# Four of sixteen S tiles made on VectorE in a graph layer's scatter kernel

## The edit

VectorE makes S of the gathered block, tiles 12 to 15, by one product per chunk, with weights read from the table `w_t`; ScalarE makes tiles 0 to 11. A new semaphore per buffer, `gathered_weighed`, tells TensorE of it, and `find_hits` waits for it too.

```diff
@@ weigh (ScalarE)
                 wait(act, scattered[j], i)
-                for t in range(TILES):
+                for t in range(QUADS * GRP):
                     last = nc.scalar.activation(S[:, j, t, :], hit[:, j, :, t], ACT.Copy, scale=w_now[:, j, t:t + 1])
@@ VectorE
             def find_hits(i, j):
                 wait(dve, S_ready[j], i)
+                wait(dve, gathered_weighed[j], i)
...
+            def weigh_gathered(i, j):
+
+                dve.wait_ge(hit_ready[j], i + 1)
+                wait(dve, scattered[j], i)
+                weights = w_t[:, bass.ds(i * (ROUND * ROWS_PER) + j * ROWS_PER + ROWS_PER - 1, 1), ROW_TILES - GRP:ROW_TILES
+                              ].rearrange("p s t -> p (s t)").unsqueeze(2)
+                tiles = slice(QUADS * GRP, TILES)
+                nc.vector.tensor_tensor(S[:, j, tiles, :], hit[:, j, :, tiles].rearrange("p n t -> p t n"),
+                                        weights.to_broadcast([P, GRP, W]), ALU.mult).then_inc(gathered_weighed[j], 1)
@@ make (VectorE)
                     find_hits(0, 0)
                     find_hits(0, 1)
+                    dve.wait_ge(repeats_cleared, 1)
+                    weigh_gathered(0, 0)
...
                     add_blocks(i, j, 2)
+                    if exists(i, j + 1):
+                        weigh_gathered(*at(i, j + 1))
                     if j % PER == 0:
                         find_places(i, j // PER, min(PER, n - j))
@@ scatter (TensorE)
                 pe.wait_ge(S_ready[j], i + 1)
+                pe.wait_ge(gathered_weighed[j], i + 1)
```

More of the change, by code:

```diff
@@ L205, in gnn_kernel @@
         hit_ready = [sem(f"hit_ready{j}") for j in range(ROUND)]
+        gathered_weighed = [sem(f"gathered_weighed{j}") for j in range(ROUND)]
         S_ready = [sem(f"S_ready{j}") for j in range(ROUND)]
```

## The computation

```python
h = jnp.maximum(_layernorm(x, axis=-1), 0.0)
# _L0_gnn_ref(h, edge_attr_64, edge_weight1, src, dst, W_node, W_review):
h = feat @ W_node.T
rf = review_feat @ W_review.T
m = (h[src_idx] + rf) * edge_w
rst = jax.ops.segment_sum(m, dst_idx, num_segments=N_NODES)
# and
x = x + rst
```

## Where the time went without the edit

| | before |
|---|---|
| time, median of 3 runs | 330.0 us (328.59 to 330.88) |
| the profiled execution, its own time | 330.97 us |
| its span | 329.2 us |
| TensorE matmul busy | 297.7 us (90%) |
| TensorE weight loads busy | 279.4 us (85%) |
| VectorE busy | 250.6 us (76%) |
| ScalarE busy | 219.4 us (67%) |
| GpSimd busy | 212.2 us (64%) |
| S by ScalarE, line 504 | 816 activates, 202.9 us, mean 338 ns |

### Profiler output for the unedited kernel

One profiled execution on the slowest core, in us unless ns is written; L12 is line 12 of the kernel. 1 busy time (PEld: TensorE's weight loads), 2 busy tenths in 40 slices (PEclk: granted clock), 3 DMA queues, 4 the chain that ended last, 5 costly groups with the idle time before them and its releaser, 6 DMA issues.

```text
span 329.2 us, 12166 instructions
## 1 busy us (share of the span) xinstructions
PE 297.7 (90%) x4295; PEld 279.4 (85%) x4295; DVE 250.6 (76%) x381; ACT 219.4 (67%) x879; POOL 212.2 (64%) x226
## 2 busy tenths in 40 slices
PE   0599577999999999999999999999999999979991
PEld 0499466999999999999999999999988999869970
DVE  2849385898888989898898888898887888848300
ACT  3658963877797769776976688668856896575000
POOL 8167774577767777776776777777777777670000
PEclk9999797999999999999999999999999999979855
DMA  7288777578677887886777678878777778750001
GB/s 174 73 212 194 184 170 168 129 176 188 165 186 166 185 183 165 183 187 163 184 175 183 178 169 181 191 167 179 174 185 183 167 181 173 188 117 3 2 0 30
DMA packets 135083, 51.54 MB, mean 157 GB/s; under 512 B 124411, under 2 KB 128027, under 8 KB 135065
## 3 DMA queue, kind: packets, MB, share of 16 engines
q1 hardware_dynamic: 128386, 49.43, 60.3%
q0 software_dynamic: 6528, 1.68, 6.6%
q10 hardware_dynamic: 150, 0.20, 0.2%
HBM read 50.04 MB, written 0.82 MB: 154 GB/s over the span
## 4 chain that ended last, share of the span: by engine, by line
SPq 52%; PE 23%; issue 14%; DVE 4%; DMA 3%; ACT 3%; ACTq 0%; DVEq 0%
SPq L277 30%; SPq L321 9%; PE picked L759 8%; PE picked L760 7%; SPq L308 6%; SPq L324 4%; SPq L313 3%; PE small L815 3%; PE block_sums L776 3%; ACT S L504 2%; DMA w_now<-w_t 2%; PE acc L789 1%; DMA xs<-in_x_dram 1%; DVE b L552 1%; DVE spare L548 1%
## 5 line engine op out<-in xcount | busy, mean ns | idle before, releaser
L440 POOL DMA_INDIRECT V<-h_dram,src_now x204 | 204.1, 1000 | 83.2 <-issue 68.3
L504 ACT ACTIVATE S<-hit,w_now 128x32 f32<-128x32 f16 x816 | 202.9, 338 | 64.5 <-DMA w_now<-w_t 61.2
L759 PE MATMUL picked<-h_hi,one_hot 128*128 128x208 f16 x1224 | 226.6, 255 | 2.7 <-issue 2.4
L760 PE MATMUL picked<-h_lo,one_hot 128*128 128x208 f16 x1224 | 225.9, 255 | 0.0
L622 DVE TENSOR_REDUCE V<-picked 128x64 f32<-128x832 f32 x153 | 156.4, 1022 | 49.1 <-PE picked L760 44.0
L759 PEld LDWEIGHTS picked<-h_hi,one_hot 128*128 128x128 f16 x1224 | 120.8, 99 | 9.9 <-issue 3.0
L760 PEld LDWEIGHTS picked<-h_lo,one_hot 128*128 128x128 f16 x1224 | 120.9, 99 | 0.5
L605 DVE TENSOR_SCALAR one_hot<-lo_bc,lo_id 128x1536 f16<-128x1536 f16 x102 | 62.6, 615 | 3.0 <-DMA lo_bc<-b_dram 3.0
L776 PE MATMUL block_sums<-V,S 128*32 128x80 f32 x1632 | 39.9, 240 | 0.0
L776 PEld LDWEIGHTS block_sums<-V,S 128*32 128x32 f32 x1632 | 30.1, 112 | 8.4 <-issue 8.4
L513 ACT COPY sums<-block_sums 128x80 f32<-128x80 f32 x51 | 10.7, 209 | 27.2 <-PE block_sums L776 26.8
(11 more groups left out here) (71 smaller groups left out, 41.7 us busy)
## 6 DMA issues: line engine op xcount, KB each, us to landing
V<-in_edge_attr_dram SPq DMA_DIRECT2D x204, 128.0 KB
lo_bc<-lo_dram SPq DMA_DIRECT2D x51, 336.0 KB
V<-h_dram,src_now POOLq DMA_INDIRECT x204
lo_bc<-lo_dram SPq DMA_DIRECT2D x51, 27.0 KB
lo_bc<-b_dram SPq DMA_DIRECT2D x51, 21.0 KB
src_now<-in_src_dram SPq DMA_DIRECT2D x51, 2.0 KB
w_now<-w_t SPq DMA_DIRECT2D x25, 16.0 KB
src_row<-in_src_dram SPq DMA_DIRECT2D x1, 384.0 KB
```

The costliest lines, as they stand in the source:

```text
L440: pool.indirect_dma_start(V[:, j, QUADS * GRP + g, F:G], None, h_dram, bass.IndirectOffsetOnAxis(src_now[:, j, g:g + 1], 0)).then_inc(rows ...
L504: last = nc.scalar.activation(S[:, j, t, :], hit[:, j, :, t], ACT.Copy, scale=w_now[:, j, t:t + 1])
L759: nc.tensor.matmul(picked(j, c)[:, g, :], edges, h_hi[:, k, :], start=(k == 0), stop=False)
L760: last = nc.tensor.matmul(picked(j, c)[:, g, :], edges, h_lo[:, k, :], start=False, stop=(k == PARTS - 1))
```

## On the chip

Run time stayed within half a per cent, down by 0.45%.

The kernel with the change takes 328.16 us, median of 20 runs (326.18 to 330.48), against 329.85 us for the kernel before in the same sessions (20 runs, 328.48 to 330.98). The ratio is 0.9955, 95% interval 0.9937 to 0.9972; by it the change is 1.5 us faster, 0.9 to 2.1 (the two medians are 1.7 us apart). The profiled execution took 328.51 us with a span of 326.5, close to its median; that of the kernel before took 330.97 us, at the slow end of its runs. So the two traces differ by more (2.7 us of span) than the two kernels do.

A forecast was written before the change was run, and what follows sets the result against it. The prediction took TensorE to bound the kernel, its work untouched, with 0 change in the steady part. Its terms summed as 330.0 - 1.0 - 0.3 + 0.2 + 0.5 = 329.4; it forecast 329.2 us, 326.5 to 332.5.

The forecast's parts named there:

- 1.3 us at the start: TensorE's waits for sums copies: 1.0 us off the first, 0.3 off a second, short one.
- 0.7 us of costs: On TensorE's waits: +0.2 us for the product ahead of the reach reductions, +0.5 for one more semaphore wait per chunk.
- ScalarE is not what TensorE waits for in the steady part; its idle time only grows.: Steady part of the loop: ScalarE loses about 1.0 us a chunk, but the time there changes by 0.
- the S group gets 1.0 us shorter: ScalarE, each chunk: four of sixteen activates go, at about 0.25 us each, so about 1.0 us.
- 0.9 us for sums at 247.50: TensorE's second, short wait for a sums copy: may go in part, counted as 0.3 us gained.
- The product pushes the next reduces back, and the idle time takes that up.: VectorE, each chunk: the product delays two reduces by 0.2 us; 0.46 us of idle time absorbs it; steady part 0.
- the case that was feared most: Steady part: VectorE's slack unusable, 0.1 us exposed in each of 51 chunks, 335 us; slower by over 1% had chance 0.13.
- At the start the sums copy, and TensorE, come forward by 1.0 us.: First sums copy, a 3.6 us TensorE wait: twelve activates instead of sixteen bring it forward, 1.0 us gained.
- One product ahead of the reach reductions: +0.2.: VectorE at the start: one product stands ahead of the reach reductions that TensorE waits for, costing 0.2 us.
- One more semaphore wait of TensorE per chunk: +0.5.: TensorE, each chunk: one more semaphore wait costs 0 to 0.03 us, 51 times, likeliest +0.5 us in all.

## Looking back

### Why the prediction was right in its range, and where a step of it missed

The forecast was 329.2 us (326.5 to 332.5) and no difference over 1%; measured were 328.16 and 0.45% less. The class and the range held. The way there was in part another one: the sum forecast a gain of 0.6 us, made of 1.3 us at the start against 0.7 us of costs. In the traces the start gave next to nothing, the largest of the costs (0.5 us for a semaphore wait) did not come, and the gain came from the end of the loop and with the clock. That the total is near is partly luck. The sum was 329.4; the forecast was put 0.2 us below it without a reason.

**The main cause.** The change gains because ScalarE's S group is 0.96 us shorter (3.97 to 3.01), in a chain that becomes critical only after 240 us: weights land, S group, sums copy, TensorE's combine. In the trace before, four steps there were longer than 5.295 us, by 1.62 us together; with the change none was. The chain becomes critical because SyncE issues its loads without a pause at 10.83 us per two chunks while TensorE takes 10.59, so that the weights come 0.24 us later with every pair. This was shown by leaving S as it was and issuing the weights from ScalarE's queue: SyncE was ahead again, the four long steps were gone (43 steps in 227.71 us, before 229.33), and the time fell by 1.0 us (ratio 0.997, 0.9947 to 0.9994). With the change on top of that the kernel took 328.11 us against 328.40, so little or nothing of its gain was left. All eight traces agree. In the five with long steps late in the loop the chain of work that ended last runs through SyncE's issues for 52 to 64% of the span; in the three without (the change, and both kernels with the weights issued by ScalarE) for 5%.

**How much of the gain it is.** Not all 1.62 us. In that execution two late deliveries of weights took 2.97 and 3.51 us from issue to first use instead of the usual 2.2, which made the long steps longer; another trace, with ScalarE making sixteen tiles (VectorE's product went to a tile that nothing reads) and no slow delivery late in the loop, lost 0.62 us. At equal mean clock (0.960 to 0.962) the change is 0.5 us faster (328.14 against 328.64). The rest, about 1 us of the measured 1.5, goes with the clock, which was under 0.96 in 4 of 20 executions with the change and in 25 of 45 before. Whether the change causes that, by taking waits away from TensorE, stays open.

**"ScalarE is not what TensorE waits for in the steady part; its idle time only grows."** This step failed. (That the S group gets 1.0 us shorter was right: 0.96.) It is true from 61 to 240 us and false from 240 to 286. The stretch from 130 to 210 us showed a full TensorE, and the middle was taken for the whole. The wait that told of it, 0.9 us for sums at 247.50, was named, but it was put down to the start and priced at 0.3; it and its neighbours cost 1.62 in that trace. Two signs stood in the profile before. The chain that ended last was SyncE's issuing for 52% of the span and TensorE's for 23%. And ScalarE's idle time ahead of S groups, waiting for weights, was 61.2 us in total and grew, unevenly, from 1.4 us at 69 us over 2.2 at 112 and 3.0 at 199 to 3.8 at 243.

**The product pushes the next reduces back, and the idle time takes that up.** Right, with a size that was somewhat off. The product took 375 ns, not 280. It overlaps its neighbours: from its start to the next it takes 0.29 us, and VectorE's busy time grew by 0.23 us a chunk (11.7 us over 51), against 0.2. The idle time before the third reduce shrank from 0.46 to 0.34 us in one chunk and 0.40 in the next, and TensorE's step stayed at 5.295. So the case that was feared most, 0.1 us of the product exposed in each chunk, did not come. The Trainium skill, VectorE: DVE Perf Modes, in the section on the TRN2 errata, gives (N+151)/0.96 ns for an fp32 tensor_tensor add, checked there at 512 and 2048 elements; for 128 that is an estimate of 291 ns. The 128x128 f32 comparison of before (280 ns) is near it; the product, whose f16 input is read in steps of 32 bytes, was 84 ns over it.

**At the start the sums copy, and TensorE, come forward by 1.0 us.** In the trace by 0.31 us (37.66 to 37.35): the shorter group gave its 0.96, but the weights landed 0.66 us later (34.19 instead of 33.53) in that execution. The third combine was 0.2 us later than before (56.02 against 55.80). What the start is worth in the median was not resolved.

**One product ahead of the reach reductions: +0.2.** Right, 0.25 us (wait 3.97 to 4.22). A second of the same kind was missed: a product also stands ahead of the flag that TensorE reads, +0.26 (2.15 to 2.41). In eight traces the wait for the flag took 2.41 to 2.45 us with that product and 2.12 to 2.15 without.

**One more semaphore wait of TensorE per chunk: +0.5.** It cost nothing: the step is 5.295 us with and without it, and the idle time of the weight loads ahead of each scatter stayed at 0.16 us.

**What the halves cost.** With VectorE's product alone (ScalarE still making sixteen tiles) the kernel was 1.5 us slower (ratio 1.005, 1.002 to 1.0079); of that 0.5 us is the two waits above, and the rest stays open. With ScalarE's twelve tiles alone (the product made in the first round only, so that the other four tiles keep old weights) it was 2.0 us faster by the medians, 328.06 against 330.06 (ratio 0.9913, 0.9883 to 0.9943). So the product costs something, though nothing in the middle of the loop. Another way to earlier S groups was to stage the weights of two chunks ahead of four attribute loads on SyncE's queue, S as before: 326.76 us against 330.06, with TensorE 2.4 us earlier at the third combine and 1.5 us of long steps still there.

**The clock behind the flag.** 1.4 us of the 2.7 us between the two profiled spans lie in the step with the flag, where the granted clock from 286 to 296 us was 0.83 before and 1.00 after. Over eight traces that step took 7.6 to 7.9 us in four and 9.0 to 9.6 in four, with and without the change. So the change does not decide it in a single execution. The three traces without long steps late in the loop all kept the clock, and of the five with such steps four lost it; that is too few to call it an effect or to rule one out.

### What to carry to other kernels

A bound read in the middle of a loop is not the bound at its end: compare the pace of every queue with that of the busiest engine (here 10.83 against 10.59 us), and expect the lead of the one to be used up before the loop ends. The chain that ended last is the first thing to read: here it ran through the late queue for half the span. An engine's idle time that grows from round to round tells of the drift, not of its price (with the change it grew to 4.9 us and cost nothing). A difference between two single traces can be larger than that of the kernels; compare the clock of all executions before it is explained. A shorter chain behind a late queue only puts the crossing off; the cure is to take issues off that queue, and a kernel let go earlier at its start meets the late queue earlier and gives part of the gain back.

### What the runs showed of the hardware

- Issuing is work. SyncE spends 0.53 us on a `w_now` staging and 2.8 us on four attribute loads, and at 10.83 us per two chunks it was slower than TensorE (10.59) while the DMA engines were 76% busy. The Trainium skill, DMA: Bandwidth & Descriptors, "Issuing engines are not separate DMA queues", says that issuing from several engines only saves the sequencer's time, "usually small relative to the DMA itself". The run with the weights issued by ScalarE agrees on what is saved, the issuing time; here that was enough to take away the long steps late in the loop.
- Issuing the weights ahead of four 128 KB loads instead of behind them did not shorten the time from their issue to their first use: it was 2.7 us instead of 2.2 (medians of one trace each). Single deliveries took up to 3.5 us in the kernel before.
- After one and the same wait the clock may or may not fall. With waits at the flag of 2.41, 2.42, 2.13 and 2.13 us TensorE went on at full clock; with 2.15, 2.45, 2.42 and 2.12 us it ran for some 3 us at half (matmuls start every 0.17 us instead of 0.09), which made the step with the flag 1.4 to 1.7 us longer than where the wait was the same and the clock stayed. The length of the wait does not tell the two apart.
